# Attention and feed-forward on eight cores: transposed scores one head at a time, a lag of three units, magnitude passes shared with VectorE, X of batch 0 in its own DMA

## The chip, the cores and the metric

The kernel runs on all 8 cores of one Trainium2 chip. Each core computes two of the 16 batches, and no data passes between cores. The metric is the device time of the slowest core in microseconds (us). Engines: PE is TensorE (matrix products, into PSUM), PEld its weight loads, DVE is VectorE, ACT is ScalarE, POOL is GpSimd, SP is SyncE, which here only issues DMAs. PSUM has 8 banks of 512 float32 values on each of 128 partitions.

## The reference

For each batch, x is 128 channels by 256 positions, the context is the same size.

```
x = x + attention(layernorm(x), context, mask)     # 16 heads of 8 channels, 256 targets, 256 sources
    q, k, v = W x + b ;  dot = q.k / sqrt(8) ;  dot = mask * dot - (1 - mask) * 1e6
    amap = softmax(dot) * mask ;  out = amap . v
x = x + ffn(layernorm(x))
    h   = rms_norm(x) * w_norm
    gv  = act_quant(h) . ternary(w_gv)^T           # 256 -> 2048, value and gate
    out = act_quant(value * silu(gate)) . ternary(w_out)^T
ternary(w): scale = 1 / mean(|w|); clip(round(w * scale), -1, 1) / scale
```

The mean of |w| over each whole weight matrix is what the "magnitudes" below sum up.

## The kernel before, in words

**Loads.** SP issues `first` (X and the context of batch 0, 256 KB), `second` (640 KB: batch 1, the norm weights, Wv, places of the mask rows), and then six cuts of the weights, 512 KB each, four of w_gv and two of w_out. ACT issues `keys` (Wq, Wk and batch 0's mask), the small `rows` (mask rows), and the value bias.

**Start.** PE runs warm-up products on a tile of ones (`keep_warm`, L961) until the loads are there. DVE takes mean and variance of X (`moments`, L610), cuts the mask rows into three bf16 parts (`cut_mask`, L642), normalises X into `xl` (L626), and evacuates the projections of k and q into `full` (L630) and their two rests (`cut_rest`, `cut_low`). POOL does the reciprocal roots, clears the padded values (`clear_values`, L318), and cuts the parts of batch 1. PE projects k of batch 0, spreads the mask rows, projects k of batch 1 and q of batch 0.

**Stacks.** For scores with float32 precision in bf16 products, each group of four heads (a unit: 4 units a batch, 8 in all) has a k stack and a q stack. `fill_stack` (L988) is seven products into one PSUM bank, `evacuate_stack` (L448) ACT's copy of it into SBUF. `stack_set` counts the copies, in ACT's order. The two heads of a pair lie in the upper and the lower 64 rows of the stack.

**Units.** `scores(u, pair)` (L1005) makes targets x sources for two heads in two banks (banks 0 and 1, or 2 and 3); DVE takes the maxima over the sources (`maxima`, L678), splits them into two bf16 numbers (L685), PE transposes them (L1042), DVE evacuates them (L693), and SP writes them by DMA into two rows of the q stack (L276). Then `scores_transposed(u, pair)` (L1021) makes sources x targets, with the maxima already subtracted, for two heads in banks 4 and 5, ACT takes the exponential of each head (L487), and `values(u, k)` (L1058) multiplies them by the values. From unit 6 on the heads have four banks (4, 5, 2, 3). PE works through one list in order: its loop is over n, with scores of unit n, the transpose of the maxima of unit n-1, and, LAG = 2 units behind n, the transposed scores of u = n - LAG and the values of u - 1. A group waits for `exp_ready` of the heads that had its banks.

**Weights.** ACT sums |w| of cut c in `magnitudes` (L465), cut 0 before the first exponential and one more after each of the first five units. DVE and PE make the mean of it (`weight_sum` L699, `weight_total` L1078, `weight_mean` L704, at unit TOTALS_STEP = 6), then POOL rounds the cuts (L347) and DVE clips those of w_gv (L713).

**Tail.** `gather` (L719) takes numerators and denominators of a batch out of PSUM, `normalise` (L739) makes the residual, the second norm and the quantised input, and the two feed-forward products, gates and outputs follow, batch by batch. DVE's order: the last maxima, three clips, gather of batch 0, its normalisation, gather of batch 1, and so on. Four units (`pv_done` 4) must be finished for the first gather, all eight for the second.

## Time and profile before

| | |
|---|---|
| median of 3 runs | 100.24 us (99.48 to 100.75) |
| the profiled execution | 99.48 us, span of its slowest core (core 3) 97.9 us |
| spans of the eight cores | 94.2 to 97.9 us |
| PE busy | 71.6 us (73%) |
| DVE busy | 63.4 us (65%) |
| ACT busy | 47.5 us (48%) |
| POOL busy | 33.8 us (34%) |

The span runs from the first to the last instruction of a core. Busy time is summed over the instructions of an engine, and a busy PE is not PE at its peak, as products are pipelined. In the rows an idle time stands in brackets with what released the engine. L and a number is the line of the kernel that issued the instruction; one line in a helper can belong to several stages.

### The profile page before, as it was taken

The page shows a single profiled execution, that of the slowest core. Times are in us where ns is not written, and L with a number is a line of the kernel's source. Part 1 is how long each engine was busy: PE and PEld are TensorE (multiplying, and loading weights), DVE is VectorE, ACT ScalarE, POOL GpSimd, SP SyncE. Part 2 cuts the span into 40 slices and gives each one's busy share as a digit, 9 for nine tenths or more (in the row PEclk, how much of TensorE's full clock was granted, in tenths as well). Part 3 has the DMA queues.
Part 4 walks back from the last instruction along what each step waited for, and adds up shares of the span by engine and source line. Part 5 has one row for each costly group of instructions (what it writes and reads, how often), then busy time and mean ns, then how long its engine had stood idle before and what let it go on. Part 6 is the DMA issues. An engine that isn't in the chain of part 4 may idle for free.

```text
span 97.9 us, 2007 instructions; the slowest of 8 cores (94.2 to 97.9 us)
## 1 busy us (share of the span) xinstructions
PE 71.6 (73%) x554; PEld 38.0 (39%) x554; DVE 63.4 (65%) x158; ACT 47.5 (48%) x87; POOL 33.8 (34%) x54
## 2 busy tenths in 40 slices
PE   4632999999995767676668385969994770799870
PEld 3322656565743323233223121131283350269540
DVE  4735652988639190911917924997499899996831
ACT  0603204345687958666594747364410590486220
POOL 4949000240005000000005996576537485127000
PEclk9996559999999999999999955555899999589997
DMA  0799999300000000000000000000000000000011
GB/s 0 235 239 199 269 306 398 129 10 1 1 0 2 10 2 0 2 0 0 8 0 2 0 2 3 8 0 0 3 0 0 0 0 0 7 0 0 0 57 57
DMA packets 1769, 4.77 MB, mean 49 GB/s; under 512 B 343, under 2 KB 600, under 8 KB 1758
## 3 DMA queue, kind: packets, MB, share of 16 engines
q1 hardware_dynamic: 1600, 4.36, 14.8%
q10 hardware_dynamic: 158, 0.28, 1.0%
q8 instruction: 5, 0.08, 0.3%
q14 instruction: 6, 0.05, 0.2%
HBM read 4.35 MB, written 0.26 MB: 47 GB/s over the span
## 4 chain that ended last, share of the span: by engine, by line
PE 49%; issue 18%; ACT 13%; DVE 9%; DMA 6%; POOL 1%; ACTq 1%; DVEq 0%; POOLq 0%
PE ps L1071 11%; PE ps L997 9%; ACT probs L492 7%; PE ps L1037 6%; DMA rows<-in_rows 6%; PE ps L963 4%; PE ps L1016 3%; PE ps L1095 3%; PE ps L1001 3%; ACT qstk L451 2%; PE ps L950 2%; PE ps L971 1%; ACT kstk L451 1%; PE ps L958 1%; DVE mneg L681 1%
## 5 line engine op out<-in xcount | busy, mean ns | idle before, releaser
L492 ACT ACTIVATE probs<-ps 128x512 f32<-128x512 f32 x32 | 17.4, 594 | 12.5 <-PE ps L1037 12.5
L681 DVE TENSOR_REDUCE mneg<-ps 128x4 f32<-128x1024 f32 x16 | 19.4, 1214 | 0.7 <-PE ps L1016 0.7
L1071 PE MATMUL ps<-probs,vpad 128*32 128x256 f32 x128 | 14.0, 487 | 3.7 <-ACT probs L492 1.9
L351 POOL TENSOR_SCALAR w_raw<-w_raw,winv 128x1024 f32<-128x1024 f32 x6 | 6.8, 1137 | 21.6 <-DVE winv L708 21.6
L963 PE MATMUL ps<-ones 128*128 128x256 bf16 x96 | 13.1, 294 | 1.4 <-POOL ones L303 1.4
L695 DVE COPY mT<-ps 16x128 bf16<-16x128 bf16 x8 | 1.7, 210 | 15.3 <-PE ps L1054 15.3
L963 PEld LDWEIGHTS ps<-ones 128*128 128x128 bf16 x96 | 9.9, 105 | 4.2 <-issue 2.1
L1037 PE MATMUL ps<-qstk,kstk 64*128 64x256 bf16 x64 | 7.5, 320 | 4.5 <-ACT probs L492 4.5
L451 ACT ACTIVATE kstk<-ps 128x512 bf16<-128x512 f32 x8 | 4.8, 597 | 8.1 <-PE ps L1001 8.1
L1037 PEld LDWEIGHTS ps<-qstk,kstk 64*128 64x128 bf16 x64 | 2.5, 99 | 11.5 <-issue 11.4
L1071 PEld LDWEIGHTS ps<-probs,vpad 128*32 128x32 f32 x128 | 3.4, 121 | 7.9 <-issue 7.6
L1016 PE MATMUL ps<-kstk,qstk 64*128 64x256 bf16 x64 | 6.3, 274 | 0.1
L1001 PE MATMUL ps<-m_row,second 128*128 128x512 bf16 x16 | 6.3, 394 | 0.0
L467 ACT ACTIVATE w_ternary<-w_raw 128x1024 bf16<-128x1024 f32 x6 | 6.3, 1050 | 0.0
L1095 PE MATMUL ps<-w_ternary,hT 128*128 128x512 bf16 x16 | 5.1, 475 | 1.2 <-ACT hT L515 1.2
L451 ACT ACTIVATE qstk<-ps 128x512 bf16<-128x512 f32 x7 | 4.2, 597 | 2.7 <-PE ps L1001 2.4
L354 POOL TENSOR_SCALAR w_ternary<-w_raw 128x1024 bf16<-128x1024 f32 x4 | 4.2, 1044 | 0.6 <-POOL w_raw L351 0.6
L1016 PEld LDWEIGHTS ps<-kstk,qstk 64*128 64x128 bf16 x64 | 2.0, 94 | 5.3 <-issue 5.3
L515 ACT ACTIVATE hT<-ps 128x256 bf16<-128x256 bf16 x2 | 0.8, 384 | 6.6 <-PE ps L1090 6.6
L997 PE MATMUL ps<-full_k,places 128*128 128x256 bf16 x16 | 3.4, 295 | 0.7 <-ACT qstk L451 0.7
L396 POOL TENSOR_TENSOR wu<-gated,value_copy 128x512 f32<-128x512 f32 x2 | 2.5, 1270 | 4.0 <-ACT value_copy L529 3.8
L522 ACT ACTIVATE th<-ps,gate_scale 128x512 f32<-128x512 f32 x4 | 2.8, 688 | 2.3 <-PE ps L1095 2.3
(153 smaller groups left out, 135.7 us busy)
## 6 DMA issues: line engine op xcount, KB each, us to landing
w_raw<-in_gv SPq DMA_DIRECT2D x4, 512.0 KB, 11.7
w_raw<-in_wo SPq DMA_DIRECT2D x2, 512.0 KB, 13.5
second<-in_second SPq DMA_DIRECT2D x1, 640.0 KB, 8.2
keys<-in_keys ACTq DMA_DIRECT2D x1, 260.0 KB, 5.0
first<-in_first SPq DMA_DIRECT2D x1, 256.0 KB, 4.5
qstk<-mT SPq DMA_DIRECT2D x16, 2.0 KB
y<-hr SPq DMA_DIRECT2D x2, 128.0 KB, 1.7
rows<-in_rows ACTq DMA_DIRECT2D x1, 15.0 KB
```

Of the source, the lines that this page charges most:

```text
L351: rounded = nc.gpsimd.tensor_scalar(w, w, winv[:, n:n + 1], ROUND, ALU.mult, ALU.add)
L451: nc.scalar.activation((kstk if n == "k" else qstk)[:, b, q].rearrange("p i t -> p (i t)"), bank(STACK_BANK[n][b][q]), ACT.Copy).then_inc( ...
L467: nc.scalar.activation(w_ternary[:, c], w_raw[:, c], ACT.Abs, accum_out=wsum[:, c:c + 1]).then_inc(cut_summed, 1)
L492: nc.scalar.activation(probs[:, u % 3, j:j + heads], ps[:, st_bank(h):st_bank(h) + heads], ACT.Exp).then_inc(exp_ready, heads)
L681: nc.vector.tensor_reduce(mneg[:, u, :, pair, :], src.rearrange("p h (k s) -> p h k s", k=TB), AX.X, ALU.max, negate=True).then_inc(max_re ...
L963: nc.tensor.matmul(bank(where, T), ones[:].bitcast(BF16)[:, 0:P], ones[:].bitcast(BF16), start=True, stop=True)
L997: nc.tensor.matmul(bank(at, T, half * T), places[:, i, a, q, half], part, start=(a == 0 and half == 0), stop=False)
L1001: nc.tensor.matmul(bank(at).rearrange("p (i t) -> p i t", i=2), mask_places[:, i], m_row[:, b * T:(b + 1) * T].unsqueeze(1).to_broadcast([ ...
L1016: last = nc.tensor.matmul(bank(S_BANK + 2 * pair + p, T, k * T), qstk[own, b, q, pair, k * P:(k + 1) * P], kstk[own, b, q, pair, :], start ...
L1037: last = nc.tensor.matmul(bank(st_bank(h + p), T, k * T), kstk[own, b, q, pair, k * P:(k + 1) * P], qstk[own, b, q, pair, :], start=True, ...
L1071: last = nc.tensor.matmul(region(b, q // 2)[32 * j:32 * j + 32], vblocks[:, b, k, q, 32 * j:32 * j + 32], probs[:, u % 3, j, k * T:(k + 1) ...
L1095: last = nc.tensor.matmul(bank(where), hT[:, b, k, :], wgvT[:, k, at:at + HALF], start=(k == 0), stop=(k == KCH - 1))
```

## The change

- SP loads X of batch 0 alone (128 KB) with a semaphore of its own, then `rows` (taken off ACT's queue), then the context of batch 0, then `second`. DVE's moments wait for X alone.
- PE begins with 16 warm-up products instead of 12, and runs 5 instead of 2 after the first key projection; the 2 after the second are gone. The key projection of batch 1 comes after three stacks, ahead of the first scores, no longer ahead of the query projection of batch 0.
- `scores_transposed` makes one head at a time, in the alternating banks 4 and 5, and waits for the exponential of the head two before it (four before it from unit 6 on). Before, it made two heads and waited for both.
- LAG is 3. In an iteration PE now has: scores (n,1), heads 0 and 1 of unit u, transpose of the maxima n-1, values (u-1,0), scores (n+1,0), head 2, values (u-1,1), head 3. The query projection of batch 1 and four of its stacks come before the loop, three stacks after units 0 and 1. Their banks and the counts of `stack_set` follow.
- ACT sums |w| of cuts 0 and 1 only, both before the first exponential. DVE sums cuts 2 to 5, after the maxima of units 2 to 5. The total of w_gv comes at unit 5.
- DVE normalises the input of batch 1 ahead of the maxima (1,1), and evacuates q of batch 1 after them, ahead of unit 2. POOL clears the padded values only after q of batch 0 is evacuated.

```diff
--- before.py
+++ after.py
...
 M_ROWS = 2 * MASK_ROWS + 1
 LAST_UNITS = 5
-LAG = 2
+LAG = 3
 SMALL = 2 + 4 + 2
-TOTALS_STEP = 6
-WARM_START, WARM_KEYS, WARM_QUERIES, WARM_HIDDEN, WARM_DOWN = 12, 2, 2, (30, 14), (30, 6)
+TOTALS_STEP = 5
+ACT_CUTS = 2
+WARM_START, WARM_KEYS, WARM_HIDDEN, WARM_DOWN = 16, 5, (30, 14), (30, 6)
 S_BANK, ST_BANK, MISC = 0, 4, 7
 O_BANKS = ((6, 6), (0, 1))
 H_BANK, GATE_BANK, VALUE_BANK, OUT_BANK = (7, 1), (2, 0), (4, 2), (6, 5)
 PROJECT_BANK = {"k": (1, 7), "q": (0, 6)}
 V_BANK, M_BANK = 6, 2
-STACK_BANK = {"k": ((4, 5, 6, 7), (5, 4, 7, 7)), "q": ((6, 4, 5, 4), (6, 7, 7, 7))}
-UNIT_STACKS = (1, 3, 5, 7, 10, 11, 13, 15)
-MISC_STACKS = {1: 7, 2: 11, 3: 12, 4: 14, 5: 15}
+STACK_BANK = {"k": ((4, 5, 6, 7), (5, 4, 5, 4)), "q": ((6, 4, 5, 4), (6, 7, 6, 7))}
+UNIT_STACKS = (1, 3, 5, 7, 12, 13, 14, 15)
+MISC_STACKS = {1: 7, 3: 13, 4: 15}
 def build(nc, first_in, keys_in, second_in, bv_in, rows_in, gv_in, wo_in, out):
     B, C, T = out.shape
...
         ps = ctx.enter_context(nc.psum_tensor("ps", [P, 8, 512], F32))
-        ld_first, ld_keys, ld_second, ld_bv, ld_rows = (
-            sem("ld_first"), sem("ld_keys"), sem("ld_second"), sem("ld_bv"), sem("ld_rows"))
+        ld_x0, ld_first, ld_keys, ld_second, ld_bv, ld_rows = (
+            sem("ld_x0"), sem("ld_first"), sem("ld_keys"), sem("ld_second"), sem("ld_bv"), sem("ld_rows"))
         ld_cut = [sem(f"ld_cut{c}") for c in range(CUTS)]
         pool_step, dve_step = sem("pool_step"), sem("dve_step")
         minus_round_set, half_power_set = sem("minus_round_set"), sem("half_power_set")
...
         @block.sync
         def _(sp):
-            sp.dma_start(first[:], first_in).then_inc(ld_first, 16)
+            sp.dma_start(first[:, 0:T], first_in[:, 0:T]).then_inc(ld_x0, 16)
+            sp.dma_start(rows[:], rows_in).then_inc(ld_rows, 16)
+            sp.dma_start(first[:, T:], first_in[:, T:]).then_inc(ld_first, 16)
             sp.dma_start(second[:], second_in).then_inc(ld_second, 16)
             def load_maxima(u):
...
             place_query_parts()
             input_root(0)
+            pool.wait_ge(full_ready["q"], 1)
             clear_values()
             cut_parts("k", 1)
             input_root(1)
...
         @block.scalar
         def _(act):
             act.dma_start(keys[:], keys_in).then_inc(ld_keys, 16)
-            act.dma_start(rows[:], rows_in).then_inc(ld_rows, 16)
             act.dma_start(bv_vectors[:], bv_in).then_inc(ld_bv, 16)
             act.wait_ge(ones_set, 1)
             nc.scalar.activation(table_touch[:], ones[:, 0:1], ACT.Copy).then_inc(table_touched, 1)
...
             evacuate_v(1)
             evacuate_stack("k", 1, 1)
             magnitudes(0)
+            evacuate_stack("k", 1, 2)
+            evacuate_stack("k", 1, 3)
+            magnitudes(1)
+            evacuate_stack("q", 1, 0)
             def exponential(u, j, heads):
                 h = STRIPS * u + j
...
                 for j in range(STRIPS):
                     exponential(u, j, 1)
                 if u == 0:
-                    evacuate_stack("q", 1, 0)
                     evacuate_stack("q", 1, 1)
+                    evacuate_stack("q", 1, 2)
                 elif u == 1:
-                    evacuate_stack("k", 1, 2)
-                elif u == 2:
-                    evacuate_stack("q", 1, 2)
-                    evacuate_stack("k", 1, 3)
-                elif u == 3:
                     evacuate_stack("q", 1, 3)
-                if u < CUTS - 1:
-                    magnitudes(u + 1)
             copy_high()
             for b in range(B):
                 evacuate_hT(b)
...
             def moments(b, step):
                 if step == 0:
-                    dve.wait_ge(ld_second if b else ld_first, 16)
+                    dve.wait_ge(ld_second if b else ld_x0, 16)
                     nc.vector.bn_stats(stats[:, b], X[b]).then_inc(stats_ready, 1)
                 elif step == 1:
                     dve.wait_ge(stats_ready, b + 1)
...
                                       ).then_inc(max_evacuated, 1)
 
+            def magnitudes(c):
+                dve.wait_ge(ld_cut[c], 16)
+                done["cut", c] = mark(nc.vector.tensor_reduce(wsum[:, c:c + 1], w_raw[:, c], AX.X, ALU.add,
+                                                              apply_absolute_value=True))
+
+
             def weight_sum(n):
-                dve.wait_ge(cut_summed, (GV_CUTS, CUTS)[n])
+                dve.wait_ge(cut_summed, ACT_CUTS)
+                after(done["cut", (GV_CUTS, CUTS)[n] - 1])
                 nc.vector.tensor_reduce(wtotal[:, n:n + 1], wsum[:, GV_CUTS * n:(GV_CUTS, CUTS)[n]], AX.X,
                                         ALU.add).then_inc(sums_ready, 1)
+
             def weight_mean(n):
                 dve.wait_ge(totals_ready, n + 1)
...
                     evacuate("k", 1)
                 else:
                     evacuate_maxima(u - 1)
-                if u == 2:
-                    evacuate("q", 1)
+                if u == 1:
+                    normalise_input(1)
                 if u == TOTALS_STEP:
                     weight_mean(0)
                 maxima(u, 1)
...
                     for step in range(3):
                         moments(1, step)
                 elif u == 1:
-                    normalise_input(1)
+                    evacuate("q", 1)
+                elif u < CUTS:
+                    magnitudes(u)
                 if u == TOTALS_STEP - 1:
                     weight_sum(0)
             evacuate_maxima(UNITS - 1)
...
             project("k", 0)
             keep_warm(WARM_KEYS, V_BANK)
             spread_mask_rows()
-            pe.wait_ge(ld_second, 16)
-            project("k", 1)
-            keep_warm(WARM_QUERIES, V_BANK)
             pe.wait_ge(xl_ready, 1)
             project("q", 0)
...
                                                 start=True, stop=True)
                 last.then_inc(scored, 1)
-            def scores_transposed(u, pair):
+            def scores_transposed(u, j):
                 b, q = divmod(u, SLOTS)
-                h = STRIPS * u + 2 * pair
-                if pair == 0:
+                h, pair, p = STRIPS * u + j, j // 2, j % 2
+                own = slice(HALF_ROWS * p, HALF_ROWS * (p + 1))
+                if j == 0:
                     pe.wait_ge(max_loaded[u], 32)
                 if u > LAST_UNITS:
-                    pe.wait_ge(exp_ready, h - 2)
+                    pe.wait_ge(exp_ready, h - 3)
                 elif u == LAST_UNITS and pair:
                     pe.wait_ge(max_ready, 2 * UNITS)
                 elif h >= 2:
-                    pe.wait_ge(exp_ready, h)
-                elif pair == 0:
-                    pe.wait_ge(stack_set, 9)
+                    pe.wait_ge(exp_ready, h - 1)
+                elif h == 0:
+                    pe.wait_ge(stack_set, 11)
                 for k in range(TB):
-                    for p in range(2):
-                        own = slice(HALF_ROWS * p, HALF_ROWS * (p + 1))
-                        last = nc.tensor.matmul(bank(st_bank(h + p), T, k * T),
-                                                kstk[own, b, q, pair, k * P:(k + 1) * P], qstk[own, b, q, pair, :],
-                                                start=True, stop=True)
-                last.then_inc(scoredT, 2)
+                    last = nc.tensor.matmul(bank(st_bank(h), T, k * T), kstk[own, b, q, pair, k * P:(k + 1) * P],
+                                            qstk[own, b, q, pair, :], start=True, stop=True)
+                last.then_inc(scoredT, 1)
+
             def transpose_maxima(u):
                 pe.wait_ge(max_split, u + 1)
...
                 if k == 0 and u < UNITS - 1:
                     pe.wait_ge(exp_ready, STRIPS * (u + 1))
                 if u == 0 and k == 0:
-                    pe.wait_ge(v_padded, TB * B)
-                    pe.wait_ge(stack_set, 10)
+                    pe.wait_ge(stack_set, 14)
                 if q == 0 and k == 0:
                     if b:
                         pe.wait_ge(max_ready, 2 * UNITS)
...
             fill_stack("k", 0, 0)
             fill_stack("q", 0, 0)
             fill_stack("k", 0, 1)
+            pe.wait_ge(ld_second, 16)
+            project("k", 1)
             scores(0, 0)
             fill_stack("q", 0, 1)
             scores(0, 1)
...
             fill_stack("k", 1, 0)
             pe.wait_ge(v_padded, TB)
             project_values(1)
+            pe.wait_ge(v_padded, TB * B)
+            pe.wait_ge(xl_ready, B)
+            project("q", 1)
+            scores(2, 1)
+            transpose_maxima(1)
             pe.wait_ge(stack_set, 6)
             fill_stack("k", 1, 1)
+            scores(3, 0)
+            pe.wait_ge(stack_set, 8)
+            fill_stack("k", 1, 2)
+            pe.wait_ge(stack_set, 9)
+            fill_stack("k", 1, 3)
+            pe.wait_ge(full_ready["q"], B)
+            fill_stack("q", 1, 0)
             for n in range(LAG, UNITS + LAG + 1):
                 u = n - LAG
                 if n < UNITS:
                     scores(n, 1)
-                if n == 5:
-                    pe.wait_ge(stack_set, 13)
-                    fill_stack("k", 1, 3)
+                if u < UNITS:
+                    scores_transposed(u, 0)
+                    scores_transposed(u, 1)
                 if n <= UNITS:
                     transpose_maxima(n - 1)
                 if n == TOTALS_STEP:
                     weight_total(0)
                 if n == UNITS + 1:
                     weight_total(1)
-                if u == 0:
-                    pe.wait_ge(xl_ready, B)
-                    pe.wait_ge(v_padded, TB * B)
-                    project("q", 1)
                 if u:
                     values(u - 1, 0)
                 if n < UNITS - 1:
                     scores(n + 1, 0)
                 if u < UNITS:
-                    scores_transposed(u, 0)
+                    scores_transposed(u, 2)
                 if u:
                     values(u - 1, 1)
                 if u < UNITS:
-                    scores_transposed(u, 1)
+                    scores_transposed(u, 3)
                 if u == 0:
-                    pe.wait_ge(full_ready["q"], B)
-                    fill_stack("q", 1, 0)
-                    pe.wait_ge(max_evacuated, 2)
+                    pe.wait_ge(max_evacuated, 3)
                     fill_stack("q", 1, 1)
+                    pe.wait_ge(stack_set, 12)
+                    fill_stack("q", 1, 2)
                 elif u == 1:
-                    pe.wait_ge(max_evacuated, 3)
-                    fill_stack("k", 1, 2)
-                elif u == 2:
                     pe.wait_ge(max_evacuated, 4)
-                    fill_stack("q", 1, 2)
-                elif u == 3:
-                    pe.wait_ge(max_evacuated, 5)
                     fill_stack("q", 1, 3)
             pe.wait_ge(winv_ready, 2)
             for b in range(B):
```

## Rows read from the trace of the kernel before

**Rows 1.** The list of cores: span and mean granted clock.

```profile
core 0: 96.9 us, clock 0.904
...
core 2: 94.3 us, clock 0.982
core 3: 97.9 us, clock 0.872
```

**Rows 2.** The timeline, start of core 3: start us, us, engine, line, operation [idle before].

```profile
7.30 0.60 ACT L435 ACTIVATE m_full<-rows 6x256 f32<-6x256 f32 x1 [3.30 <-DMA rows<-in_rows]
...
9.70 0.41 DVE L626 TENSOR_SCALAR xl<-first,aggr,rstd 128x256 f32<-128x256 f32 x1
...
16.65 0.39 PE L1016 MATMUL ps<-kstk,qstk 64*128 64x256 bf16 x4
```

**Rows 3.** The timeline, start of core 2.

```profile
4.92 0.60 ACT L435 ACTIVATE m_full<-rows 6x256 f32<-6x256 f32 x1 [0.99 <-DMA rows<-in_rows]
...
7.61 0.97 DVE L626 TENSOR_SCALAR xl<-first,aggr,rstd 128x256 f32<-128x256 f32 x1
...
9.69 1.06 PE L950 MATMUL ps<-xl,keys 128*128 128x256 f32 x2
...
11.98 0.42 DVE L662 TENSOR_TENSOR low_q<-rest_q 128x256 bf16<-128x256 f32 x1
...
14.34 0.39 PE L1016 MATMUL ps<-kstk,qstk 64*128 64x256 bf16 x4
```

**Rows 4.** Windows, core 3: stretch, length, busy PE, PEld, DVE, ACT, POOL, clock, DMA.

```profile
28.00:51.00 23.00, 15.99 (x161) 7.57 (x160) 11.60 (x23) 16.90 (x32) 1.22 (x2) 1.00 0.01 2
...
57.00:71.00 14.00, 12.06 (x91) 3.18 (x83) 8.82 (x26) 6.89 (x14) 9.20 (x12) 0.55 0.01 3
```

**Rows 5.** Groups of instructions: xcount, busy us, mean ns, idle before and releaser.

```profile
L492 ACT ACTIVATE probs<-ps 128x512 f32<-128x512 f32 x32 | 17.4, 594 | 12.5 <-PE ps L1037 12.5
L681 DVE TENSOR_REDUCE mneg<-ps 128x4 f32<-128x1024 f32 x16 | 19.4, 1214 | 0.7 <-PE ps L1016 0.7
...
L695 DVE COPY mT<-ps 16x128 bf16<-16x128 bf16 x8 | 1.7, 210 | 15.3 <-PE ps L1054 15.3
```

**Rows 6.** The timeline of core 3, first units.

```profile
28.79 0.48 DVE L637 SCALAR_TENSOR_TENSOR full_q<-ps,keys,qmask 128x256 f32<-128x256 f32 x1 [0.42 <-PE ps L950]
...
29.33 1.09 ACT L492 ACTIVATE probs<-ps 128x512 f32<-128x512 f32 x2
...
35.29 1.08 ACT L492 ACTIVATE probs<-ps 128x512 f32<-128x512 f32 x2 [0.73 <-PE ps L1037]
...
36.52 0.40 PE L1037 MATMUL ps<-qstk,kstk 64*128 64x256 bf16 x4 [0.76 <-ACT probs L492]
...
37.01 1.09 ACT L492 ACTIVATE probs<-ps 128x512 f32<-128x512 f32 x2 [0.64 <-PE ps L1037]
```

**Rows 7.** The timeline of core 3, DVE's two gathers.

```profile
61.29 0.48 DVE L723 SCALAR_TENSOR_TENSOR den_swapped<-ps,keys,den 128x256 f32<-128x256 f32 x1
...
71.22 0.48 DVE L723 SCALAR_TENSOR_TENSOR den_swapped<-ps,keys,den 128x256 f32<-128x256 f32 x1 [1.17 <-PE ps L1071]
```

**Rows 8.** Groups of DVE on core 3: the reductions of 512.

```profile
L833 DVE TENSOR_REDUCE umax<-wu 128x1 f32<-128x512 f32 x4 | 2.6, 680 | 0.5 <-POOL wu L396 0.5
```

**Rows 9.** The chain that ended last: start us, us, what.

```profile
17.04 0.78 PE ps L997 x6
...
34.97 0.24 PE ps L1037 x4
...
38.96 0.55 PE ps L1071 x8
...
57.65 0.54 PE ps L1037 x4
```

**Rows 10.** The timeline of core 1, exponentials of two late units.

```profile
57.70 2.07 ACT L492 ACTIVATE probs<-ps 128x512 f32<-128x512 f32 x4 [0.59 <-PE ps L1037]
...
61.03 2.07 ACT L492 ACTIVATE probs<-ps 128x512 f32<-128x512 f32 x4 [1.26 <-PE ps L1037]
```

## The prediction, made before the changed kernel ran

> **What bounds the kernel now.** I read the list of cores first, since the slowest core is the time. The spans run from 94.3 to 97.9 us and one program runs on all of them [rows 1]. Two things separate the cores. The first is when the attention starts: on core 3 the mask rows reach ScalarE at 7.30 us and the first score group stands at 16.65, on core 2 at 4.92 and 14.34 [rows 2, 3]. The second is the granted clock: core 3 shows 1.00 from 28 to 51 us and 0.55 from 57 to 71, so the lower level, 1.2 GHz, for most of that stretch [rows 4]; core 0 has a mean clock of 0.904 where core 2 has 0.982 [rows 1].
>
> The groups of instructions then say what runs in the attention itself. No engine is full there: from 28 to 51 us DVE is busy 11.6 and ACT 16.9 of 23 us [rows 4]. The exponentials have 12.5 us of idle time before them, all released by the transposed scores of line 1037, and DVE waits 15.3 us for the transpose of the maxima, line 1054 [rows 5]. That is a round trip: a pair of exponentials ends, PE starts the next pair 0.14 us later, and ACT can begin 0.49 us after that. In the timeline the pairs start at 35.29 and 37.01, 1.72 us for work that takes 1.08 [rows 6]. PE stands in order behind this wait, and the transpose of the maxima stands behind PE, so DVE inherits it. A unit of four heads holds two such round trips and what PE and ACT do between them. From the first gather (61.29 on core 3) DVE runs the normalisations nearly without a hole, and that tail takes 36.6 us to the end of the span [rows 7].
>
> So I count three pieces of core 3, against its own execution (99.48 us, span 97.9, so 1.58 around it; the median of the three runs, 100.24, is 0.76 above it): start to first scores 16.65; first scores to first gather 61.29 - 16.65 = 44.64; tail 36.6.
>
> **The start.** Rows are now second on SP's queue, behind 128 KB of X, and no longer behind 260 KB of keys on ACT's. Their landing is bounded by 7.30 (no earlier) and a little under 4.92; I take 4.92, since they have less ahead of them than on core 2. X in a smaller DMA can only be earlier. The other half, the second load and the weights are issued about 0.9 us later on SP (two issues more); the queue is backed up by its bytes, the keys are later than the first half anyway, and the weights are first read some 20 us on, so I cost this at nothing; if the second load came later than the first stack's last product, its lateness would count in full.
>
> Clearing the padded values moves behind full_q on POOL. On core 2 it lay beside xl, which took 0.97 us where core 3's took 0.41 [rows 2]; I take back 0.56. Nobody waits for the cleared tile until the values are projected, 6 us after the first scores. PE then goes from the mask rows to q, without the key projection of batch 1: q starts at about 8.2 instead of 9.69 [rows 3], but DVE must first finish the parts of k (about 9.6), so low_q comes at 10.8 instead of 11.98. From there core 2 needs 2.36 us to the scores [rows 3]; the key projection now stands in that gap and adds 0.6, so the first scores come at 13.8. For the slowest core I take 14.2, with 0.4 for keys that are later there. Term: 14.2 - 16.65 = -2.5 us; ends 0 (rows and keys late as before) and -3.5. The four and three more warm-up products fill a wait of PE and cost nothing.
>
> **The middle, counted from the first scores.** The ramp gets slower. Query projection of batch 1 comes at +10.9, when ACT has copied the values, and DVE's evacuation of it is now ahead of unit 2: DVE has done four maxima from +0.5 on, with the splits, k of batch 1, its moments and its normalisation between them (3.4), by +8.7, and is idle until +11.7. Before, that evacuation started at 28.79, +12.1 [rows 6], and stood after the maxima of (2,0); now these end at +13.4. ACT does magnitudes 0 and 1 and three stacks before the first exponential, which comes at +18.2 instead of 29.33 - 16.65 = +12.7. Each is covered only because maxima and stacks of later units are made meanwhile; the lag of three pays this.
>
> After +12.2 DVE is the bound. Two maxima at 1.21 us, the split, the evacuation and their gaps are 2.87 a unit, [rows 5, 6]; six units 17.2. Four magnitude passes, 128x1024 from SBUF, are not in the trace on DVE. A reduction of 512 takes 0.68 [rows 8] and one of 1024 from PSUM 1.21 [rows 5]; between 1.1 and 1.36 I take 1.25 each: 5.0. Three waits remain: for the transposes of units 2 and 3 (0.3 and 0.8, as PE has the two stacks of batch 1 in that iteration) and for the weight total (1.0), which PE can only start after evacuation 4. PE waits there 0.9 too, with values and scores queued behind it, but the next scores are wanted later. Sum 24.3, so the last maxima end at +36.5. The last transpose stands behind unit 5's first two groups, and these behind unit 4's exponentials (+37.2, below): evacuated at +38.1, so 1.6; weight sum and three clips +1.4: first gather at +39.5. Before 44.64. Term: -5.1 us.
>
> This needs PE and ACT to keep up. PE per unit at the full clock: two score groups of at most 0.39 [rows 2], four heads of 0.24, values 2 x 0.55 [rows 9], transpose 0.2: 3.0 us, and 0.5 of waiting, under DVE's 4.1. A single head's group is not in the trace: it is two products where the pair has four in 0.24 [rows 9]. At least half of that, at most all of it if the pair's halves overlapped; six products of 256 columns over all rows take 0.78, 0.13 each [rows 9], so four in 0.24 did overlap, and I take the upper end. The Trainium skill, page "TensorEngine Tiling (Array Packing)", section Key Properties, says that row tiles can multiply in parallel; by this rule the change gives that overlap up and a pair costs twice, as the row suggests. ACT per unit: 2.1 us of exponentials and at most two stacks.
>
> **The heads.** With two alternating banks two heads need 0.14 + 0.49 + 0.60 = 1.22 instead of 1.72. In the last three units, with four banks and the first two heads issued ahead of the values, a unit is two heads back to back (1.0), the transposed group of the third behind the first values (0.14 + 0.55 after the last head before it), the fourth behind the second values at +1.45, 0.48 to its exponential and 0.6 for it: 2.5 us at the full clock where core 1 has 3.33 [rows 10]. Unit 4's groups stand behind the last scores, which wait for the maxima (6,1), +33.5; its exponentials end at +37.2 by the same steps. With the copy of batch 0's region (0.4) and three late units the exponentials end at 37.2 + 0.4 + 7.5 = +45.1, the last values at +46.4. The second gather is due 9.93 - 1.17 = 8.8 us after the first (core 3, its wait taken off [rows 7]), at +48.3: 1.9 us of cover.
>
> At the half clock that cover is gone. A pair took 0.54 [rows 9]; the heads take 0.43 each, values 1.05 twice (double the 0.55), so a late unit takes 4.0 us, 1.5 more. Three of them, 4.5 us, exceed the cover by 2.6, of which core 3's tail already holds 1.17. Since the slowest core ran at the lower level there, and PE has no larger share of the time than now, I count one such core as the slowest again: +1.4.
>
> **The tail** is the same work in the same order: DVE, POOL and ACT unchanged from the first gather. POOL's rounding starts about 8 us earlier, so the clips no longer wait for it; nothing is gained twice.
>
> **Sum:** 97.9 - 2.5 - 5.1 + 1.4 = 91.7; with 1.58 around it 93.3 against 99.48, and 94.0 against the median.
>
> **Rivals.** *Full clock on every core.* The warmer start and shorter idle times speak for it, the fall on cores 0 and 3 against it. 91.7 - 1.4 = 90.3, median 92.6. *DVE waits anyway.* The transpose now stands behind two heads' groups, and the second of them behind the unit's last exponential; a late exponential delays the transpose and DVE behind it. If each of five units loses 0.6 more, or if the rows land as late as before (2.5), it is 96.5 or so. For it: 15.3 us of such waits now. Against: the heads' groups wait one exponential earlier than the values did.
>
> *Slower: the half clock through the attention.* With single heads PE's unit at 1.2 GHz is two score groups 1.1, heads 1.7, values 2.1, transpose 0.2, waits 0.5: 5.6 us against DVE's 4.4. If the clock falls when PE stops for ACT before the first exponential, and stays, five units end at +46.3 with the fills, three late ones at +58.3 and the second gather near +59, 10 us past its due time: 90.3 + 10 = 100.3, median 102.7. It decides only from some six of eight units on. Against it: 1.00 from 28 to 51 us now, with PE no busier. *The change does nothing*, if the tail had a bound of its own, POOL's rounding say, that the attention only hides. But the first gather follows DVE's own order, so it is unlikely; 99 to 101.
>
> **Chances:** forecast 0.50, full clock 0.20, DVE waits 0.17, nothing 0.06, half clock throughout 0.07. The range, 91.0 to 98.5, takes in the first three and the ends of the start term. A difference under 2% (below 2.0 us) is what a measurement hardly tells from none: faster 0.84, same 0.09, slower 0.07.
>
> **What would show it.** Right: rows on ScalarE before 5.5 us on all cores, first scores near 14; DVE over nine tenths busy from the maxima of unit 2 to those of unit 7; first gather some 39 to 40 us after the first scores; magnitudes near 1.25 us; exponentials of a unit 0.61 us apart. Wrong: DVE idle before the transposed maxima as before; a single head's group above 0.3 us at the full clock; a second load that holds up the first stack; the lower clock before 45 us.

## The result, and the profile after

The median of twelve runs fell from 99.48 us (98.66 to 100.75) to 91.55 us (89.76 to 94.52). The ratio is 0.911 with a 95% interval of 0.904 to 0.919. The interval takes each kernel's undisturbed runs, which for the changed kernel are three of the twelve, at 89.76, 90.69 and 90.93 us, and not the profiled execution of 91.63 us. Their middle value lies 0.3 us under my range of 91.0 to 98.5. The median of all twelve lies just inside it, and the ratio of the two medians is 0.920.

The list of cores, for the profiled execution:

```profile
core: us from the first to the last instruction, mean granted TensorE clock
...
core 1: 90.0 us, clock 0.938
...
core 3: 86.2 us, clock 0.955
```

Core 1 alone stands out; the others end between 86.2 and 87.7. Before, the spread was 94.2 to 97.9. The groups of instructions of that page (busy us and mean ns of one, then the idle time before them and its releaser):

```profile
L499 ACT ACTIVATE probs<-ps 128x512 f32<-128x512 f32 x32 | 18.1, 600 | 6.4 <-PE ps L1043 6.1
L681 DVE TENSOR_REDUCE mneg<-ps 128x4 f32<-128x1024 f32 x16 | 19.4, 1212 | 1.1 <-PE ps L1023 1.1
...
L701 DVE TENSOR_REDUCE wsum<-w_raw 128x1 f32<-128x1024 f32 x4 | 4.9, 1213 | 0.0
L695 DVE COPY mT<-ps 16x128 bf16<-16x128 bf16 x8 | 1.7, 207 | 3.6 <-PE ps L1060 3.6
```

DVE waited 15.3 us for the transposes before, now 3.6; ACT waited 12.5 us for the transposed scores, now 6.1 [rows 5]. The magnitude pass on DVE takes 1.213 us, where I took 1.25. DVE's timeline on core 3 shows how the middle now runs (start, duration; idle before in brackets):

```profile
24.29 0.48 DVE L637 SCALAR_TENSOR_TENSOR full_q<-ps,keys,qmask 128x256 f32<-128x256 f32 x1 [3.19 <-PE ps L960]
24.69 1.22 DVE L681 TENSOR_REDUCE mneg<-ps 128x4 f32<-128x1024 f32 x1
...
27.41 1.21 DVE L701 TENSOR_REDUCE wsum<-w_raw 128x1 f32<-128x1024 f32 x1
28.54 1.22 DVE L681 TENSOR_REDUCE mneg<-ps 128x4 f32<-128x1024 f32 x1
30.01 0.21 DVE L695 COPY mT<-ps 16x128 bf16<-16x128 bf16 x1 [0.26 <-PE ps L1060]
...
34.74 0.21 DVE L695 COPY mT<-ps 16x128 bf16<-16x128 bf16 x1 [0.78 <-PE ps L1060]
...
51.69 0.47 DVE L731 SCALAR_TENSOR_TENSOR den_swapped<-ps,keys,den 128x256 f32<-128x256 f32 x1
...
60.45 0.47 DVE L731 SCALAR_TENSOR_TENSOR den_swapped<-ps,keys,den 128x256 f32<-128x256 f32 x1
```

The first scores of core 3 are at 12.54 (row below). The pass at 27.41 fills what was idle time behind the split, and the two waits for transposes of 0.26 and 0.78 are those the prediction priced at 0.3 and 0.8. The first gather is at 51.69, 39.15 after the first scores, and the second 8.76 later.

So the three pieces of the slowest core stand like this (us; "forecast" is the prediction's sum, its half clock term in the line of the tail's stall):

| piece | before, core 3 | forecast | after, core 1 | after, core 3 |
|---|---|---|---|---|
| start to first scores | 16.65 | 14.2 | 15.28 | 12.54 |
| first scores to first gather | 44.64 | 39.5 | 40.24 | 39.15 |
| stall before the second gather by the half clock | in the tail | +1.4 | 0 | 0 |
| first gather to the end | 36.6 | 36.6 | 34.5 | 34.5 |
| span | 97.9 | 91.7 | 90.0 | 86.2 |

The middle came as forecast on core 3 and on the other cores (39.13 to 39.23), and 1.1 us longer on core 1. The start and the tail did not come as forecast. All three differences go with PE's clock. The middle of core 1 first (windows: length, busy us of PE, PEld, DVE, ACT and POOL with their counts, granted clock):

```profile
24.00:26.00 2.00, 1.22 (x7) 0.70 (x5) 0.00 (x0) 1.23 (x3) 0.00 (x0) 1.00 0.00 0
...
28.00:30.00 2.00, 2.00 (x11) 0.74 (x10) 1.90 (x4) 0.96 (x2) 0.89 (x2) 0.50 0.00 0
```

The clock is at its lower level, 1.2 GHz, from 28 to 30, in the stacks ahead of the first exponential, which comes 18.98 us after the first scores where the other seven cores have 17.89. This is the lower clock before 45 us that the prediction named as a sign of being wrong, and it fell on the core that sets the time.

The rows of PE at the start say why core 1 is late there. First core 1:

```profile
5.71 1.19 PE L960 MATMUL ps<-first,keys 128*128 128x256 f32 x2 [0.72 <-DMA first<-in_first]
...
11.16 0.63 PE L1004 MATMUL ps<-low_k,places 128*128 128x256 bf16 x2
...
15.28 0.39 PE L1023 MATMUL ps<-kstk,qstk 64*128 64x256 bf16 x4
```

and core 3:

```profile
5.02 1.19 PE L960 MATMUL ps<-first,keys 128*128 128x256 f32 x2
...
9.21 0.38 PE L1004 MATMUL ps<-low_k,places 128*128 128x256 bf16 x2
...
12.54 0.39 PE L1023 MATMUL ps<-kstk,qstk 64*128 64x256 bf16 x4
```

Core 1 waits 0.72 us for the context of batch 0, and its groups of the stacks take 0.63 us where core 3's take 0.38, until about 13.7 us. The clock column shows 1.00 in this stretch; that it is the lower level is read from the durations, since the same groups take 0.63 again around 28 to 30 us, where the column shows 0.50. The first scores are 2.7 us later than on core 3: 0.7 by the wait, the rest by the clock. The wait alone doesn't do it. Cores 2, 5 and 7 waited longer, 0.79 to 1.08 us, and have their first scores at 13.1 to 13.5. Core 5:

```profile
5.55 0.67 PE L960 MATMUL ps<-first,keys 128*128 128x256 f32 x2 [0.96 <-DMA first<-in_first]
```

On these three the first projection takes 0.67 instead of 1.19, so their clock had risen before it. Core 3 projects in 1.19 as core 1 does, but without a wait. In this execution only the core with both is late.

In the tail it is the gate products (line 1100, eight of 512 columns a batch). Core 3:

```profile
66.01 3.57 PE L1100 MATMUL ps<-w_ternary,hT 128*128 128x512 bf16 x8 [0.63 <-ACT hT L522]
...
73.33 1.89 PE L1100 MATMUL ps<-w_ternary,hT 128*128 128x512 bf16 x8 [0.62 <-ACT hT L522]
```

and core 0, whose tail is 35.9 us (its granted clock is 0.50 from 73.2 to 75.2, core 3's 1.00):

```profile
66.09 2.96 PE L1100 MATMUL ps<-w_ternary,hT 128*128 128x512 bf16 x7 [0.84 <-ACT hT L522]
...
73.11 3.57 PE L1100 MATMUL ps<-w_ternary,hT 128*128 128x512 bf16 x8 [0.62 <-ACT hT L522]
```

The tail is 34.5 us on five cores, where batch 1's gates run at 2.4 GHz, and 35.9 on three, where they run at the lower level. Slow gates of batch 0 cost nothing: core 3 has them, and the short tail.

### The profile page after: what moved, and what is told of

Same layout as the page of the kernel before. It is cut to its first block, busy times and chain, and to the rows that moved or that the text cites. A ratio compares the mean times of both kernels' runs of the same rounds, so it can differ in the third digit from the quotient of the medians.

```text
span 90.0 us, 2029 instructions; the slowest of 8 cores (86.2 to 90.0 us)
## 1 busy us (share of the span) xinstructions
PE 74.4 (83%) x559; PEld 41.1 (46%) x559; DVE 68.5 (76%) x162; ACT 43.6 (48%) x79; POOL 34.1 (38%) x54
## 4 chain that ended last, share of the span: by engine, by line
PE 52%; DVE 18%; issue 15%; ACT 6%; DMA 4%; SPq 1%; POOL 1%; DVEq 1%; ACTq 0%; POOLq 0%
PE ps L1004 16%; PE ps L1008 5%; PE ps L1100 5%; PE ps L1023 4%; PE ps L973 4%; PE ps L1043 4%; DMA first<-in_first 4%; PE ps L960 4%; PE ps L1076 3%; DVE mneg L681 3%; DVE den_swapped L743 2%; ACT qstk L454 2%; PE ps L981 2%; PE ps L968 1%; DVE w_ternary L723 1%
## 5 line engine op out<-in xcount | busy, mean ns | idle before, releaser
L499 ACT ACTIVATE probs<-ps 128x512 f32<-128x512 f32 x32 | 18.1, 600 | 6.4 <-PE ps L1043 6.1
L973 PE MATMUL ps<-ones 128*128 128x256 bf16 x101 | 15.3, 318 | 1.4 <-POOL ones L306 1.4
L973 PEld LDWEIGHTS ps<-ones 128*128 128x128 bf16 x101 | 11.4, 114 | 5.4 <-issue 2.6
L1076 PE MATMUL ps<-probs,vpad 128*32 128x256 f32 x128 | 10.6, 389 | 1.4 <-ACT probs L499 1.2
L1043 PE MATMUL ps<-qstk,kstk 64*128 64x256 bf16 x64 | 9.9, 270 | 1.4 <-ACT probs L499 1.3
L1043 PEld LDWEIGHTS ps<-qstk,kstk 64*128 64x128 bf16 x64 | 3.7, 93 | 7.7 <-issue 7.4
L1008 PE MATMUL ps<-m_row,second 128*128 128x512 bf16 x16 | 7.0, 440 | 0.0
L701 DVE TENSOR_REDUCE wsum<-w_raw 128x1 f32<-128x1024 f32 x4 | 4.9, 1213 | 0.0
L637 DVE SCALAR_TENSOR_TENSOR full_q<-ps,keys,qmask 128x256 f32<-128x256 f32 x2 | 1.0, 484 | 4.2 <-PE ps L960 4.2
L1004 PE MATMUL ps<-low_k,places 128*128 128x256 bf16 x16 | 3.8, 326 | 0.0
```

The costliest lines, as they stand in the source:

```text
L499: nc.scalar.activation(probs[:, u % 3, j:j + heads], ps[:, st_bank(h):st_bank(h) + heads], ACT.Exp).then_inc(exp_ready, heads)
L701: done["cut", c] = mark(nc.vector.tensor_reduce(wsum[:, c:c + 1], w_raw[:, c], AX.X, ALU.add, apply_absolute_value=True))
L973: nc.tensor.matmul(bank(where, T), ones[:].bitcast(BF16)[:, 0:P], ones[:].bitcast(BF16), start=True, stop=True)
L1004: nc.tensor.matmul(bank(at, T, half * T), places[:, i, a, q, half], part, start=(a == 0 and half == 0), stop=False)
L1008: nc.tensor.matmul(bank(at).rearrange("p (i t) -> p i t", i=2), mask_places[:, i], m_row[:, b * T:(b + 1) * T].unsqueeze(1).to_broadcast([ ...
L1043: last = nc.tensor.matmul(bank(st_bank(h), T, k * T), kstk[own, b, q, pair, k * P:(k + 1) * P], qstk[own, b, q, pair, :], start=True, stop ...
```

## The experiments

Each was run beside the kernel before; the ratio is against it, with its 95% interval. Rows and pieces are those of the one profiled execution of each. All times of stages are counted from a core's first scores unless said otherwise. Two theories were on trial at first. By the one, the gain in the middle comes from single heads in alternating banks. By the other it comes from the place of the groups in PE's order and from DVE's passes, and single heads give nothing.

**1. The changed kernel once more.** 

> The changed kernel once more, as the base for the others. Both theories: 91 to 92 us, ratio to before 0.91 to 0.92. My ledger theory says every core shows the same middle (first scores to first gather 39.1 to 39.3 us at the full clock) and that the tail takes one of two lengths, 34.5 or 35.9 us, by whether PE's granted clock is low in the gates of batch 0 or of batch 1. The rival (the tail is shorter because POOL's rounding is over earlier) says one length for all cores, about 34.5.

92.2 us. Tails of 34.3 to 34.5 us on five cores and 35.8 to 36.1 on three, the first gather at 39.14 to 39.2 on seven cores and at 40.21 on core 0, whose clock fell between 24 and 32 us. The two tail lengths are there again, two of the three long ones on other cores: a matter of the execution, not of the core. Two late cores (2 and 7, first scores at 15.34 and 15.11) had the full clock in the first projection and lost it afterwards; core 1 waited longest for the context, 1.39 us, kept the clock and has 13.37.

**2. The kernel before with the new loads alone.**

```diff
-            sp.dma_start(first[:], first_in).then_inc(ld_first, 16)
+            sp.dma_start(first[:, 0:T], first_in[:, 0:T]).then_inc(ld_x0, 16)
+            sp.dma_start(rows[:], rows_in).then_inc(ld_rows, 16)
+            sp.dma_start(first[:, T:], first_in[:, T:]).then_inc(ld_first, 16)
...
-            act.dma_start(rows[:], rows_in).then_inc(ld_rows, 16)
...
-                    dve.wait_ge(ld_second if b else ld_first, 16)
+                    dve.wait_ge(ld_second if b else ld_x0, 16)
```

> The kernel before with only the loads changed: X of batch 0 alone, the mask rows second on SP's queue. Theory: the cores whose rows came at 7.3 to 7.6 us get them before 5.4, so their first scores move from 16.6 to 17.4 us to 14.3 to 15.3, and the slowest core, so the time, gains 1.5 to 2.3 us: 97.2 to 98 us. Rival: the keys and PE set the first scores, and the time gains under 0.5 us.

99.89 us, 1.007 (0.999 to 1.014): nothing. The mask rows are early on every core (4.42 to 6.11 us), yet the first scores stand at 15.3 to 16.6. The timeline of core 5, PE and DVE:

```profile
5.68 0.67 PE L951 MATMUL ps<-first,keys 128*128 128x256 f32 x2 [1.55 <-DMA first<-in_first]
...
10.17 1.19 PE L951 MATMUL ps<-second,keys 128*128 128x256 f32 x2 [2.83 <-DMA second<-in_second]
...
12.75 0.48 DVE L638 SCALAR_TENSOR_TENSOR full_q<-ps,keys,qmask 128x256 f32<-128x256 f32 x1 [3.21 <-PE ps L951]
```

PE now waits 2.83 us for the second load at the key projection of batch 1, and the query projection of batch 0 stands behind it; before, the longest such wait of a core was 0.73. The change moves this projection behind three stacks. That this is what makes the early rows pay is read from the wait; no run here moves the projection alone.

**3. The changed kernel with the old loads** (the same edit backwards). 

> The changed kernel with the loads of before (X and context of batch 0 in one DMA, rows on ACT's queue). Theory: some cores get their rows at 7.3 us or later again and start their scores at 15 us or later, the slowest core loses 1.5 to 2.5 us: 93 to 94 us. Rival: under 0.5 us lost.

93.88 us, 0.944 (0.935 to 0.953). The mask rows came at up to 7.91 us, the first scores at up to 17.25; middle and tail are as in the changed kernel (39.14 to 39.20, on two cores 40.24 and 40.26). The loads are worth some 2 us of the median once PE's order no longer waits for the second load.

**4. The changed kernel with the transposed scores in pairs.** Two heads in one group, in banks 4 and 5, at the places of heads 0 and 2; the wait is that of the kernel before.

```diff
-                    scores_transposed(u, 0)
-                    scores_transposed(u, 1)
+                    scores_transposed(u, 0)
...
-                    scores_transposed(u, 2)
+                    scores_transposed(u, 1)
...
-                    scores_transposed(u, 3)
```

> The changed kernel with transposed scores for two heads at a time: the first pair in the place of heads 0 and 1, the second in the place of head 2, with the waits of before; order, lag and magnitudes as changed. Theory (DVE bounds units 2 to 7, the heads only matter in the last three units): maxima to within 1 us of the changed kernel's, a late unit 3.3 us instead of 2.5, the second gather 1 to 2 us late, time 92.5 to 93.5 us. Rival (the one-head chain is what frees DVE): each unit loses 0.5 to 1 us, first gather 3 us or more later, 94.5 to 96 us.

92.26 us (90.56 to 93.62), not to be told from the changed kernel's 91.55 and 92.2. The first gather stands at 39.13 to 39.16 on six cores, as there, and the last exponential ends at 44.3, which is 1.2 us earlier than with single heads. PE's timeline shows why. The changed kernel, core 3 (start, duration):

```profile
53.34 0.39 PE L1043 MATMUL ps<-qstk,kstk 64*128 64x256 bf16 x2
53.66 0.64 PE L1076 MATMUL ps<-probs,vpad 128*32 128x256 f32 x8
```

and with pairs, core 3:

```profile
47.60 0.40 PE L1044 MATMUL ps<-qstk,kstk 64*128 64x256 bf16 x4
47.93 0.64 PE L1077 MATMUL ps<-probs,vpad 128*32 128x256 f32 x8
```

Two products of one head hold PE for 0.32 us, four products of two heads for 0.33. The two heads of a pair lie in different halves of the rows and run side by side; a head alone leaves half of the array unused. A unit's heads cost PE 1.28 us one by one and 0.66 in pairs. The Trainium skill, page "TensorE: Matmul & The Clock Gate", section "The mechanism", says that the tiles overlap when a weight load goes to another row group; the trace agrees, with 0.33 us for four products against 0.32 for two. What the alternating banks gain doesn't pay for it: with single heads the exponentials end 1.2 us later. That stays hidden, since the last values (at 46.6) are still over before the second gather (at 47.9).

**5. The changed kernel with more warm-up products in the tail**, 48 instead of 30 ahead of the gates of batch 0 and 34 instead of 14 ahead of batch 1's.

```diff
-WARM_START, WARM_KEYS, WARM_HIDDEN, WARM_DOWN = 16, 5, (30, 14), (30, 6)
+WARM_START, WARM_KEYS, WARM_HIDDEN, WARM_DOWN = 16, 5, (48, 34), (30, 6)
```

> The changed kernel with more warm-up products ahead of the transposes of the hidden input: 48 instead of 30 for batch 0, 34 instead of 14 for batch 1, so that PE has no idle time there. Theory (the tail's two lengths are the granted clock in the gates of batch 1): the clock stays at 1.00 through both gates, every core's tail is 34.5 us or less, the slowest core gains up to 1.4 us: 90.5 to 91.5 us. Rival (the tail's length is POOL's or DVE's): tails as in the changed kernel, or longer by what the added products delay the transposes, 92 to 94 us.

The tail is 34.26 to 34.47 us on all eight cores, and the gates of core 0 run at 2.4 GHz in both batches (PE's timeline):

```profile
66.28 1.67 PE L1100 MATMUL ps<-w_ternary,hT 128*128 128x512 bf16 x7 [0.84 <-ACT hT L522]
67.79 3.88 PE L973 MATMUL ps<-ones 128*128 128x256 bf16 x34
73.30 1.89 PE L1100 MATMUL ps<-w_ternary,hT 128*128 128x512 bf16 x7 [0.62 <-ACT hT L522]
```

The time is 91.77 us, 0.927 (0.916 to 0.938), no better than the changed kernel and just above the 90.5 to 91.5 expected. In the profiled execution it hangs on one core at the start:

```profile
7.69 1.11 PE L960 MATMUL ps<-first,keys 128*128 128x256 f32 x2 [2.95 <-DMA first<-in_first]
```

Core 3 waited 2.95 us for the context and had its first scores at 16.54; its span is 90.0 where the other seven have 86.0 to 87.0.

**6. The kernel before, bridged in the same way** (30 and 38 products). 

> The kernel before with 38 instead of 14 warm-up products ahead of the transposes of batch 1's hidden input, nothing else. Theory: the gates of batch 1, which ran at the lower clock on the cores of before (3.17 us on core 3 where those of batch 0 took 1.89), run at the full one, the tail of 35.8 to 37.0 us becomes 34.5 to 35.6, the time gains 1.0 to 1.5 us: 98.5 to 99 us. Rival: no gain, 100 us.

98.67 us, 0.991 (0.985 to 0.998). Tails of 34.2 to 34.3 us on the four cores whose second gather followed 8.77 us after the first, and 35.1 to 36.9 on the others. So the tail of 36.6 from which I forecast held about two microseconds that go with the clock: 1.2 of waiting before the second gather, and the rest in the gates of batch 1.

**7. The kernel before with cuts 2 to 5 summed on DVE**, after the maxima of units 2 to 5 (the new `magnitudes`, without the rest). 

> The kernel before with the magnitude passes of cuts 2 to 5 on DVE after the maxima of units 2 to 5; lag, order and loads as before. Theory (DVE waits 2 us a unit for PE, and ACT's passes lengthen the chain exponentials, transpose, maxima): first gather 2 to 4 us earlier relative to the first scores (39.8 to 41.8 instead of 43.8), time 96 to 98 us. Rival (a pass costs the same wherever it stands): first gather within 1 us of 43.8, time 99 to 100.5 us.

99.55 us, 1.006 (0.999 to 1.013), the first gather at 43.8 to 44.7, as before. ACT freed of four passes gains nothing while PE's order makes DVE wait.

**8. The changed kernel with all six cuts on ACT**, one after each of units 0 to 3. 

> The changed kernel with all six magnitude passes on ACT: cuts 2 to 5 after the exponentials of units 0 to 3; all else as changed. Theory (DVE bounds the changed middle, and ACT would take its place with 2.1 us of exponentials, 1.2 of magnitudes, stacks and round trips, 4.4 to 5.4 us a unit): first gather 1.5 to 3 us later than 39.2, time 93 to 94.5 us. Rival (order and lag are the gain, the passes are nearly neutral): first gather within 0.7 us of 39.2, or earlier, time 91 to 92.5 us.

102.2 us, 1.022 (1.009 to 1.035): slower than the kernel before, and far above the 91 to 94.5 us of both theories. DVE on core 0:

```profile
36.20 0.16 DVE L692 TENSOR_TENSOR m<-mneg 128x8 bf16<-128x8 f32 x1
40.33 0.16 DVE L709 TENSOR_REDUCE wtotal<-wsum 128x1 f32<-128x4 f32 x1 [3.98 <-ACT w_ternary L470]
40.44 1.23 DVE L683 TENSOR_REDUCE mneg<-ps 128x4 f32<-128x1024 f32 x1
```

The weight total stands in DVE's order ahead of maxima (5,0), and cut 3 is not yet summed on ACT: 3.98 us of idle time, and everything of units 5 to 7 behind it. On two cores the clock fell as well, and stayed low. The windows of core 1, in the form of those above:

```profile
40.00:50.00 10.00, 7.27 (x71) 3.10 (x69) 4.64 (x12) 6.50 (x13) 3.26 (x3) 0.88 0.01 2
50.00:60.00 10.00, 8.76 (x67) 2.36 (x60) 4.75 (x12) 6.44 (x13) 4.13 (x6) 0.50 0.01 2
60.00:70.00 10.00, 9.59 (x62) 2.82 (x62) 7.78 (x21) 5.22 (x10) 5.62 (x7) 0.50 0.01 2
```

This is the rival "half clock through the attention" of the prediction, in an experiment and for its second half: the second gather came 11.9 us after the first and the span was 99.5.

**9. The same with the total one unit later** (`TOTALS_STEP = 6`). 

> The changed kernel with all six magnitude passes on ACT as in the run before, but the weight total at unit 6 instead of 5. There, the maxima (5,0) came 5.7 us after (4,1), while PE waited for the total of which ACT's fourth pass was late. Theory (the late total was the loss, ACT's passes themselves cost under 2 us): no hole before (5,0), first gather at 39.5 to 41 us after the first scores, time 92 to 94 us. Rival (ACT is the bound with the passes on it, whenever the total comes): first gather at 42 us or later, 96 us or more.

95.61 us (93.41 to 100.31). The hole before maxima (5,0) is gone. On the four cores at full clock the first gather stands at 40.52 to 40.54, so the passes on DVE, with the total one unit earlier that they allow, are worth 1.4 us; on the other four the clock fell in between (0.61 to 0.70 on core 2 from 40 to 60 us) and it stands at 41.7 to 43.1.

**10. The changed kernel with the groups in the old order**: the first two heads behind the transpose of the maxima, the first values and the next unit's scores, the last two behind the second values.

```diff
-                if u < UNITS:
-                    scores_transposed(u, 0)
-                    scores_transposed(u, 1)
                 if n <= UNITS:
...
+                    scores_transposed(u, 0)
+                    scores_transposed(u, 1)
...
+                    scores_transposed(u, 2)
                     scores_transposed(u, 3)
```

> The changed kernel with PE's order of before inside an iteration: transpose of the maxima, values (u-1,0), scores (n+1,0), heads 0 and 1, values (u-1,1), heads 2 and 3. Lag 3, the early stacks and the passes on DVE stay. Theory (lag and early stacks free DVE, the place of the heads matters only in the late units): last maxima within 1 us of 34.9 after the first scores, first gather no later than 39.2, exponentials end 1.5 to 3 us later than 45.5, time 92 to 93.5 us. Rival (the place of the heads ahead of the values is the gain): last maxima 2 us later or more, first gather at 41 or later, clock falls on some cores, 94.5 us or more.

98.65 us, 0.984 (0.974 to 0.995). Lag 3, early stacks, DVE's passes, single heads and the new loads are all in it, and it gains 1.6% where the changed kernel gains 8.9%. The rival was right: I had expected the first gather no later than 39.2. PE's timeline of core 1, which ran at 1.00 from 28 to 60 us:

```profile
33.09 0.86 PE L1043 MATMUL ps<-qstk,kstk 64*128 64x256 bf16 x4 [1.13 <-ACT probs L499]
33.91 0.39 PE L1004 MATMUL ps<-full_q,places 128*128 128x256 bf16 x2
...
36.11 0.22 PE L1060 MATMUL ps<-identb,m 128*16 128x128 bf16 x1
```

and DVE on the same core:

```profile
36.44 0.21 DVE L695 COPY mT<-ps 16x128 bf16<-16x128 bf16 x1 [2.29 <-PE ps L1060]
```

PE waits 1.13 us for an exponential, with two stacks, scores and the transpose behind it; DVE inherits this as 2.29 us, where the changed kernel has 0.78 at that place. At the full clock the first gather comes at 42.1 instead of 39.15 and the second 9.96 after it instead of 8.76: 4.2 us in all, and the span of core 1 is 90.6. On three cores whose clock fell between 24 and 48 us the first gather came at 44.5. The slow cores lose more by the clock. Core 2, windows:

```profile
46.00:52.00 6.00, 4.70 (x54) 1.75 (x55) 5.33 (x10) 2.99 (x6) 3.61 (x4) 1.00 0.00 1
52.00:58.00 6.00, 4.29 (x39) 1.55 (x38) 4.38 (x10) 3.80 (x8) 3.18 (x5) 0.75 0.01 2
58.00:64.00 6.00, 4.68 (x40) 1.03 (x36) 3.87 (x13) 2.86 (x6) 2.81 (x5) 0.50 0.02 4
```

There the second gather came 12.58 us after the first, and the span is 95.6. So the stall before the second gather that I had forecast for the changed kernel belongs to the old order.

**11. The changed kernel with the last q stack of batch 1 one unit later**, behind the weight mean. 

> The changed kernel with the last q stack one unit later, after unit 2 instead of unit 1 (in bank 7, which the transpose of the next maxima also needs, so that transpose waits for ACT's copy of it). Theory (in the kernel before each unit's stack in bank 7 held its transpose behind the exponentials and the copy, and this is what the early stacks remove): the transpose of unit 5's maxima comes 0.7 to 1.5 us later, DVE and the first gather with it by 0.5 to 1.5. Rival (a stack more or less in a unit is covered): first gather within 0.3 us of 39.2.

93.2 us (91.21 to 94.21), too scattered to tell from the changed kernel. The first gather moved from 39.15 to between 38.92 and 38.97 on six of eight cores; on two whose clock fell (core 5 between 40 and 44 us, core 0 between 28 and 32) it stood at 40.37 and 41.24. The later place of that stack gains 0.2 us, where the theory had it lose 0.5 to 1.5.

**12. to 14. Warm-up products at the start, and both.** Experiment 12 has 26 instead of 16 products at the start, 13 has them with the bridges of experiment 5, and 14 is 13 with pairs.

```diff
-WARM_START, WARM_KEYS, WARM_HIDDEN, WARM_DOWN = 16, 5, (30, 14), (30, 6)
+WARM_START, WARM_KEYS, WARM_HIDDEN, WARM_DOWN = 26, 5, (48, 34), (30, 6)
```

12: 

> The changed kernel with 26 instead of 16 warm-up products at the start. The cores whose first scores come at 15 us or later ran the stacks before them at the lower clock, after PE had waited 0.7 to 3 us for the context of batch 0. Theory (that wait costs the clock, and the clock 1.5 us of stacks): no core's PE is idle before the first key projection for more than a few tenths, unless its load is very late, the first scores of all but such cores come by 14 us, time 90 to 91 us. Rival (late loads alone make the late cores): same spread of first scores, 12.5 to 16.5, time 91.5 to 92.5 us.

13: 

> The changed kernel with 26 warm-up products at the start and 48 and 34 ahead of the two transposes of the hidden input. Theory: tails of 34.3 to 34.5 us on every core and first scores by 14 us on most, the slowest core at 88.2 to 88.8 us of span, time 89.8 to 90.6 us. Rival: late loads keep one core at 16 us, time 91 to 92 us.

14: 

> The same with the transposed scores in pairs. Theory (the single heads are worth nothing, the order of PE's work and the passes on DVE are the gain): the same time within 0.5 us. Rival (single heads matter where the clock falls): 0.5 to 1.5 us longer.

| | median | ratio (95%) | first scores, eight cores | tail |
|---|---|---|---|---|
| 12 | 90.26 us | 0.906 (0.899 to 0.914) | 12.46 to 13.44 | 34.4 to 35.9 |
| 13 | 89.92 us | 0.900 (0.890 to 0.910) | 12.7 to 13.9 | 34.25 to 34.36 |
| 14 | 89.60 us | 0.899 (0.892 to 0.906) | 12.5 to 14.05 | 34.3 to 35.0 |

No core had its first scores after 14.05 in the profiled executions of these three, where the changed kernel had some at 15.1 to 15.3. Experiment 14 is the quickest kernel of the study, with spans of 86.7 to 87.9 us; between 13 and 14 the intervals don't separate. What is left is on some cores a first gather at 40.2 to 40.9, a microsecond behind the others: eleven of the 24 cores. Each of the eleven has a granted clock of 0.57 to 0.80 in one of the stretches of 4 us between 24 and 36 us, as core 1 of the changed kernel has, and the other thirteen have 1.00 throughout. None of the warm-up products stands there.

**15. The kernel before with more warm-up products at both places** (24 at the start, 30 and 38 in the tail). 

> The kernel before with 24 instead of 12 warm-up products at the start and 38 instead of 14 ahead of the second transpose of the hidden input. Theory (the clock at the start costs the slowest cores up to 1.5 us and in the tail 1.4, whatever the middle): 97.3 to 98.5 us. Rival (late mask rows set the start of the kernel before): no better than the tail's part, 98.5 to 99.2 us.

97.8 us, 0.981 (0.970 to 0.992). Of the 8.9% about two can be had from the old kernel by its clock alone. On three cores (0, 2 and 6) the second gather still came 10.4 to 10.5 us after the first: the warm-up does not reach the holes in the middle.

## Why the prediction was right in its direction and wrong in its number

**The middle, -5.1 us, held at the full clock**: 39.15 against 39.5. On the slowest core it was 40.24, since the clock fell to its lower level around 28 to 30 us, which the prediction had only as a sign of being wrong. At the full clock its steps held too. The evacuation of q of batch 1 came at +11.75 against +11.7, the end of maxima (2,0) at +13.4, the first exponential at +17.9 (forecast +18.2), the last exponential's end at +45.5 (+45.1), the last values' at +46.6 (+46.4). DVE was busy 21.6 of 25.5 us from the maxima of unit 2 to the last transpose, 85% and not over nine tenths. The last maxima ended at +36.1 (+36.5).

**The reason I gave for part of it was wrong.** I priced a single head between half of 0.24 us and 0.24, from the 0.24 of a pair in the chain of waits [rows 9]. It holds PE for 0.32, outside my bounds, and so does a pair. The chain shows a piece of a group, from what released the step to what it released next; the timeline shows the same pair at 34.81 with the next group at 35.12. The price of the head was to be read there. With it the 0.61 us between exponentials of a unit failed too: after a value group they are 0.89 apart, 0.57 of values and 0.32 of the head. Experiments 4 and 14 say that single heads give nothing. What carries the middle is the new order (experiment 10: 2.95 us up to the first gather at the full clock, 1.2 more up to the second, and more where the clock falls) and DVE's passes (experiment 9: 1.4 us, and the clock again), which gain nothing alone in the old kernel (experiment 7). The lag and the early stacks were never taken out by themselves. With the passes and the old order the first gather is at 42.1, where the kernel before has 43.8 at the full clock; what of these 1.7 us is theirs stays open, and so does whether the new order would work with a lag of two.

**The half clock in the late units, +1.4, was wrong.** The second gather came 8.76 or 8.77 us after the first on every core, so nothing stalled it. I had argued that PE has no larger share of the time than before. It has: 83% against 73% of the span of the slowest core, and on core 3 from 28 to 51 us 19.3 us of busy time against 16.0, both at a clock of 1.00. The fall before came after a stretch in which PE was little busy (core 3 of the kernel before, windows):

```profile
54.00:57.00 3.00, 1.20 (x14) 0.67 (x17) 2.74 (x5) 2.37 (x6) 2.85 (x3) 0.81 0.00 1
```

These are the round trips that the new order takes out; experiments 8 and 10 bring the waits and the fall back. That the fall follows from PE's idle time there is read from these traces; no run here changes PE's idle time in the middle and nothing else. Nor is it regular: on core 3 of the changed kernel PE was busy 0.97 us from 22 to 24, less than core 1's 1.22 above, and its clock stayed up.

**The tail, 36.6 kept as "the same work in the same order", was wrong by 0.7 to 2.1 us, and by 2.1 on the slowest core.** The work is the same, and its clock is not. Some 1.2 us of core 3's 36.6 was the wait before its second gather [rows 7], which I had put back by the half clock term, and the rest is batch 1's gates at 1.2 GHz. Experiments 5 and 6 show the term: with the waits of PE filled, the tail is 34.3 to 34.5 in the changed kernel and 34.2 to 34.3 in the kernel before on its four cores without the stall.

**The start, -2.5, was mis-sized, and its cause was half seen.** It is 12.5 to 13.5 on most cores, under the 14.2 and near my end of -3.5, but 15.3 on the core that sets the time. I costed the context half at nothing. Its lateness by 0.7 us, met by a clock that had not yet risen, is what makes that core late, and with 26 warm-up products no core is (experiment 12). That the rows alone bring nothing (experiment 2) is in line with my path through q, on which the moved key projection counts.

Errors of both signs met, and that the sum is off by so little is partly luck: +1.1 us and +0.7 for the start and the middle of the slowest core, -1.4 and -2.1 for the half clock and the tail. The sum is -1.7, the 90.0 of the span against the 91.7 forecast. The rival "full clock on every core", with its 92.6 and a chance of 0.20, was nearer for the second gather, but core 1 did not have the full clock either, and even this rival kept the tail.

## What to carry to other kernels

In an engine's in-order list the place of a group that waits decides more than its size: put it where what stands behind it is wanted last, and look for who inherits the wait. Take the price of a small group from the start of the next group in the timeline, not from its share of the chain. A stage whose work does not change can still change its time if the engine ahead of it is idle at another moment, so an unchanged stage needs its granted clock read as well.
